# VectorE's comparison of a weight chunk placed directly behind its scaling

## What was changed

VectorE's comparison of a chunk moves from behind the maximum of the pair's third tile to directly behind the scaling, ahead of that tile. GpSimd's wait for the comparison moves from its third operation on a chunk to its first, where it takes the place of the wait for the scales.

```diff
     def difference(chain, b):
-        chain.eng.wait_ge(scale_ready, b + 1)
+        chain.eng.wait_ge(over_ready, b + 1)
         chain.link(nc.gpsimd.tensor_tensor(w_dif[:], w_scale[:, b % 2], w_abs[:, b % MAG_BUFS], ALU.subtract))
         chain.link(nc.gpsimd.tensor_tensor(w_dif[:], w_abs[:, b % MAG_BUFS], w_dif[:], ALU.add))
 
     def signed(chain, b):
-        chain.eng.wait_ge(over_ready, b + 1)
         chain.eng.wait_ge(signs_ready, 2 * b + 2)
         chain.link(nc.gpsimd.tensor_tensor(w_dif[:], w_dif[:], w_over[:, b % 2], ALU.mult))
         nc.gpsimd.tensor_tensor(result(b), w_dif[:], w_sgn[:, b % MAG_BUFS], ALU.mult).then_inc(hat_ready, 1)
@@ maxima(u) @@
                 if (u, i) in SUM_AT:
                     quantise["scales"](dve, SUM_AT[u, i], bank_of("sum", SUM_AT[u, i], 0))
+                    quantise["over_half"](dve, SUM_AT[u, i])
                 dve.wait_ge(s_done, UNIT * u + i + 1)
...
                                                accum_out=row_max[:, u % 2, T * s + qt:T * s + qt + 1]).then_inc(s_maxed, 1)
-                if (u, i) in SUM_AT:
-                    quantise["over_half"](dve, SUM_AT[u, i])
```

## What the kernel has to compute

```python
def attn(h):                                   # 32 heads of 8, S = 512
    q, k, v = (split_heads(h @ w.T) for w in (wq, wk, wv))
    scores = q @ k.T / sqrt(8) + rel_bias      # rel_bias[q, k] depends on k - q, clipped at 63
    return merge_heads(softmax(scores) @ v) @ wo.T

def ternary_quant(w, g=64):
    w = w.astype(bfloat16); w_g = w.reshape(-1, g)
    scale = clip(mean(abs(w_g), axis=-1, keepdims=True), 1e-8, None)
    q = clip(round(w_g / scale), -1, 1)
    w_hat = (q * scale).reshape(w.shape)
    return w + stop_gradient(w_hat - w)

def ffn(h):                                    # 256 -> 2 x 1024 -> 256
    gate, up = split(h @ ternary_quant(w_gate_up).T)
    return rms_norm(silu(gate) * up) @ ternary_quant(w_proj).T

x = x + attn(layernorm(x))
x = x + ffn(layernorm(x))
```

## Where the time went without the edit

| | |
|---|---|
| Time, median of 3 runs | 223.68 us (223.6 to 226.74) |
| Span of the profiled execution, slowest core (core 2) | 220.4 us (its own time is not recorded; the 8 cores span 215.2 to 220.4 us) |
| TensorE matmul busy | 185.5 us (84%) |
| VectorE busy | 153.6 us (70%) |
| ScalarE busy | 108.2 us (49%) |
| GpSimd busy | 98.2 us (45%) |
| Chain that ended last | TensorE 56%, VectorE 22%, ScalarE 8%, DMA 7% |
| Line 739 (VectorE, bias and maximum), 128 times | 85.7 us, 713 ns each |
| Line 321 (VectorE, comparison), 12 times | 15.1 us, 1260 ns each |
| Lines 326, 327, 332, 333 (GpSimd), 12 times each | 1160, 1209, 1373 ns for the first three |

### One profiled run, no edit

The page is one execution under the profiler, slowest core; times in us unless marked ns, Lnnn a source line. Parts: engine busy times, 40 slices in busy tenths (PEclk is TensorE's granted clock), DMA queues, the critical chain, the costliest instruction groups (busy, mean ns, idle before and its releaser), DMA issues.

```text
span 220.4 us, 3908 instructions; the slowest of 8 cores (215.2 to 220.4 us)
## 1 busy us (share of the span) xinstructions
PE 185.5 (84%) x1366; PEld 78.7 (36%) x1379; DVE 153.6 (70%) x399; ACT 108.2 (49%) x171; POOL 98.2 (45%) x163
## 2 busy tenths in 40 slices
PE   2589598848979969889889889989699976999993
PEld 0454342211222212223222222223122244888882
DVE  0878599966787886898898899888800579622421
ACT  3023310217345844676677677655588743453340
POOL 4414001320198785588696686677300003343341
PEclk9999879975888985999999999999999999999999
DMA  6542440377032262151041130100101000000101
GB/s 124 141 28 63 134 160 1 93 222 237 1 99 97 74 188 73 42 184 48 8 141 37 47 113 25 49 28 0 54 22 49 27 0 0 3 1 0 52 0 48
DMA packets 8209, 14.94 MB, mean 68 GB/s; under 512 B 1428, under 2 KB 4605, under 8 KB 8189
## 3 DMA queue, kind: packets, MB, share of 16 engines
q1 hardware_dynamic: 6445, 10.37, 16.1%
q0 software_dynamic: 944, 3.41, 5.1%
q10 hardware_dynamic: 800, 0.91, 1.8%
HBM read 10.65 MB, written 3.93 MB: 66 GB/s over the span
## 4 chain that ended last, share of the span: by engine, by line
PE 56%; DVE 22%; ACT 8%; DMA 7%; issue 4%; ACTq 1%; POOL 1%; POOLq 0%; DVEq 0%
DVE ps L739 12%; PE ps L868 12%; PE ps L838 10%; PE ps L818 8%; PE ps L1174 6%; PE ps L1187 6%; PE ps L847 5%; DVE w_over L321 4%; ACT probs L778 3%; DMA eyes<-in_eyes 3%; DMA q_op<-max_rows 2%; PE ps L607 2%; PE ps L859 1%; DVE row_max L739 1%; PE ps L823 1%
## 5 line engine op out<-in xcount | busy, mean ns | idle before, releaser
L739 DVE CUSTOM_DVE_ANT_0 ps<-ps,toep 128x512 f32<-128x512 f32 x128 | 85.7, 713 | 18.7 <-PE ps L818 18.3
L778 ACT ACTIVATE probs<-ps 128x1024 f32<-128x1024 f32 x64 | 64.8, 1022 | 38.0 <-PE ps L847 37.8
L818 PE MATMUL ps<-k_op,q_op 72*128 72x512 bf16 x128 | 50.7, 406 | 1.4 <-DVE row_max L739 1.0
L838 PE MATMUL ps<-q_op,k_op 123*128 123x512 bf16 x128 | 40.7, 401 | 3.5 <-DMA q_op<-max_rows 2.1
L868 PE MATMUL ps<-probs,v_st 128*16 128x512 f32 x256 | 36.4, 634 | 0.4 <-ACT probs L778 0.4
L818 PEld LDWEIGHTS ps<-k_op,q_op 72*128 72x128 bf16 x128 | 12.3, 99 | 46.1 <-DVE row_max L739 29.4
L709 POOL CAST max_parts<-row_max 128x8 bf16<-128x8 f32 x16 | 3.0, 189 | 55.0 <-DVE row_max L739 55.0
L847 PE MATMUL ps<-near_t,hot 96*32 96x160 bf16 (+2 forms) x512 | 21.3, 239 | 0.7 <-issue 0.5
L739 DVE DVE_READ_ACCUMULATOR2_ANT row_max<- 128x1 f32 x128 | 17.9, 140 | 0.0
L1046 DVE TENSOR_TENSOR probs<-probs,ps 128x256 f32<-128x256 f32 x16 | 6.7, 420 | 15.3 <-PE ps L1174 13.4
L1174 PE MATMUL ps<-xnT,w_guT 128*128 128x256 f16 x128 | 16.4, 273 | 0.7 <-ACT xnT L1097 0.7
(11 more groups left out here) (112 smaller groups left out, 224.3 us busy)
## 6 DMA issues: line engine op xcount, KB each, us to landing
q_op<-parts_scr SPq DMA_DIRECT2D x24, 96.0 KB
w_raw<-in_w_gu POOLq DMA_DIRECT2D x4, 512.0 KB, 5.3
k_op<-parts_scr SPq DMA_DIRECT2D x21, 96.0 KB
ctx_scr<-ctx_sb SPq DMA_DIRECT2D x7, 256.0 KB, 2.0
parts_scr<-split SPq DMA_DIRECT2D x3, 384.0 KB, 5.9
w_raw<-in_w_p POOLq DMA_DIRECT2D x2, 512.0 KB, 5.2
wqk<-in_wqk_t SPq DMA_DIRECT2D x1, 512.0 KB, 7.3
out<-probs SPq DMA_DIRECT2D x4, 128.0 KB, 1.8
```

The source lines that it names most:

```text
L739: nc.vector.tensor_tensor_reduce(out=ps[:, bank, :], in0=ps[:, bank, :], in1=toep[:, P * qt:P * qt + S][:, ::-1], scale=1.0, scalar=-3.0e3 ...
L778: nc.scalar.activation(probs[:, kt % 2, 2 * pair:2 * pair + 2, :], ps[:, bank:bank + 2, :], ACT.Exp).then_inc(exp_done, 1)
L818: nc.tensor.matmul(ps[:, bank_of("tile", u, i), :], q_op[0:QK_ROWS, head, P * qt:P * qt + P], k_op[0:QK_ROWS, head, :], start=True, stop=T ...
L838: last = nc.tensor.matmul(ps[:, SHIFT_BANK + 2 * pair + s, :], k_op[0:ALL_ROWS, head, P * kt:P * kt + P], q_op[0:ALL_ROWS, head, :], start ...
```

## On the chip

Faster: a run takes 0.85% less time than it did.

The changed kernel takes 221.66 us (median of 15 runs) against 223.69 us for the kernel before (15 runs). The ratio is 0.9915, with a 95% interval of 0.9888 to 0.9941: 0.85% faster, or 1.9 us. That is clear of the noise and well inside 2%. In some runs of every kernel here the cores of one die show a lower granted clock (near 0.83) and the time is some per cent longer; all ratios leave these runs out.

A forecast was written before the change was run, and what follows sets the result against it. TensorE and VectorE were taken to bound the weight-quantising stage by turns. Settled pairs' 3.2 us less early pairs' 0.9 us gave 2.3 us saved, so 221.4 us, range 219.3 to 224.3 us; within 2%: 0.84.

The forecast's parts named there:

- GpSimd's new wait costs nothing: Quantising stage: GpSimd's split of the maxima, ahead of a chunk, already waits for all tiles behind the comparison; cost nothing.
- The settled comparison falls from 1.49 us to about 0.85 us: Settled head pair: comparison starts near 111.70 instead of 112.16, ends near 112.5; 0.6 us saved, 0.5 us net.
- TensorE's idle 0.73 us: Settled pair, before the turn at line 823: TensorE waits 0.73 us for its bank; the 0.5 us gain fits in.
- The 0.1 us for standing still until the scales are written: Settled pair: 0.1 us taken off the comparison's 0.6 us saving, leaving 0.5 us.
- Six or seven such pairs, 3.2 us: At least six of twelve comparisons at or above the median; six or seven times 0.5 us make 3.2 us.
- Two early pairs: Early pairs: the moved comparison meets a GpSimd operation; two such pairs take back about 0.9 us.
- the one with a comparison of 0.80 us: Early pair, comparison at 70.78: behind its scaling it would meet GpSimd's operation of 69.87 to 71.02, losing up to 0.6 us.
- The way to the other side: Comparison misses the 0.25 us margin, waits out GpSimd's next operation, costs 1.9 us; ten times 0.4 us gives about 227.5 us.
- The sum, 2.3 us: Whole kernel: 3.2 us from settled pairs less about 0.9 us from early pairs, 2.3 us saved.

## Review

### Why the prediction was right, and where it missed

The change made the kernel 0.85% faster (221.66 us against 223.69 us), and the forecast was 221.4 us. The main cause: in six of the twelve chunks (five on three of the eight cores) VectorE's comparison no longer has to sit out most of a GpSimd operation. It lasts 0.74 us instead of 1.49 us, TensorE gets its PSUM bank earlier, and a head pair takes 7.37 us instead of 7.96 us. Three of the chunks ahead of them lose part of that gain again, because a load that GpSimd issues there puts its operation in the comparison's way. With the comparison left in its old place and GpSimd cleared out of its way, it took 0.69 us and the pair 7.15 us; with it in its new place and GpSimd put in its way, 1.43 us and 8.06 us. So the length comes from the meeting with GpSimd, and from neither the place nor the work.

The Trainium skill, page "SBUF — State Buffer", section "🔬 SBUF: two separate sides", states such a rule: of a GpSimd operation that reads SBUF and a VectorE operation with two SBUF inputs, the one that starts first has the shared port pair for its whole instruction. The traces agree that the later one waits for the end of the earlier one. Every held-up comparison, on all cores of all seven kernels traced, ended 0.53 to 0.57 us behind the end of the GpSimd operation that it had met. It takes 0.69 us where it meets none, so it loses some 0.14 us less than the whole rest of that operation. In the other direction, the GpSimd operation that started during the comparison of a settled pair took 1.48 or 1.49 us instead of 1.16 us. The scaling, whose tensor input comes from PSUM, took 685 to 691 ns in all twelve chunks of the kernel before (core 2), though GpSimd was in an operation during most of them.

Step by step:

- *GpSimd's new wait costs nothing.* Right. With the comparison moved and the wait left as it was, comparisons and pair length were those of the whole change; with the wait moved alone they were those of the kernel before, on a core with a mean granted clock of 0.94.
- *The settled comparison falls from 1.49 us to about 0.85 us, and the pair gains 0.5 us, all of it within TensorE's idle 0.73 us.* Right in mechanism and a little low: 0.74 us and 0.59 us. The comparison was expected to end 0.6 to 0.7 us after GpSimd's operation and ends 0.54 us after it. The 0.1 us for standing still until the scales are written was 0.03 us (scaling over at 113.17, comparison started at 113.20).
- *Six or seven such pairs, 3.2 us.* Six on five of the cores, 3.5 us, and five on the other three, 2.9 us.
- *Two early pairs (pairs are counted from 0) take back 0.9 us, and the one with a comparison of 0.80 us would lose up to 0.6 us.* This is the step that failed, though its sum was of the right order. That pair, pair 5, lost next to nothing: 0.75 to 0.80 us after, 0.69 to 0.80 us before on six cores and 1.62 and 1.63 us on the other two. Three others lost on core 4, and much the same elsewhere: pairs 4, 7 and 8 went from 0.94, 0.83 and 0.77 us to 1.61, 1.65 and 1.59 us, while pair 6 won 0.71 us, together a loss of 1.7 us (1.4 us as a mean of the cores). The prediction had carried the clock times of the kernel before over to the changed one, but every pair ahead of a given one moves too. What does hold is the order of events in a pair: the load that GpSimd issues ahead of a chunk takes 0.72 to 0.79 us and sets its first operation 0.1 us ahead of the comparison. With three of these issues put behind the chunk, the three comparisons took 0.85, 0.82 and 0.82 us and the kernel came to 0.9758 of before.
- *The way to the other side: the comparison arrives behind the start of GpSimd's next operation and costs 1.9 us.* The price was set too high: in none of the traces did a comparison take more than 1.68 us. In the settled pairs the margin was 113.47 - 113.20 = 0.27 us, as forecast at 0.25 us, and it held in all but one: in pair 9 of cores 3, 4 and 5 VectorE came later and the comparison took 1.34 to 1.40 us. It did not repeat in the next pair, since each pair starts GpSimd and VectorE anew from the same maximum.
- *The sum, 2.3 us.* 1.9 us measured. At full clock, 3.5 us were won (0.59 us in each of six pairs) and 1.65 us lost; the gain had been forecast 0.3 us too low and the loss 0.75 us too low, and the two misses partly cancel. The sum had no term for the granted clock, and by the traces that is worth more than the whole gain: in one execution of the changed kernel the cores took between 85.2 and 90.3 us from pair 3's scaling to pair 14's (counted from 0), though their comparisons differ by more than 0.05 us in one pair alone. So the closeness of 221.4 to 221.66 us is partly luck.

### What to carry to other kernels

When an instruction has two durations, look at what another engine is doing when the long one starts and at what it ends with; if its end keeps a fixed distance to another engine's end, it is waiting inside its own span, and no list of waits will show it (the profile gives 0.0 us of idle time ahead of the comparisons). Such a wait can be cured by timing alone, without less work: a start 0.5 us earlier in the pair halved this instruction. The same timing has to hold in every round of the loop, so list first which rounds have an extra piece (here a load issue of 0.79 us) in the other engine's program; with three of them put behind the chunk the ratio to before was 0.9758 instead of 0.9915.

### What the runs showed of the hardware

A short standstill of TensorE can be followed by a fall of its granted clock that costs more than the standstill. In pair 8 of the changed kernel the long comparison leaves TensorE idle ahead of a score tile, on core 4:

```profile
97.70 0.39 PE L816 MATMUL ps<-k_op,q_op 72*128 72x512 bf16 x1 [1.03 <-DVE row_max L739]
...
98.35 0.23 PE L821 MATMUL ps<-id_neg,max_parts 128*24 128x128 bf16 x1 [0.26 <-DVE row_max L739]
```

What follows, in stretches of 1 us (length; TensorE busy us and matmuls; granted clock; share and GB/s of DMA), on core 4:

```profile
97.00:98.00 1.00, 0.30 (x1) 1.00 0.51 193
98.00:99.00 1.00, 0.74 (x4) 1.00 0.44 145
99.00:100.00 1.00, 1.00 (x14) 0.80 0.25 48
100.00:101.00 1.00, 1.00 (x8) 0.50 0.19 72
101.00:102.00 1.00, 1.00 (x6) 0.50 0.19 51
102.00:103.00 1.00, 1.00 (x3) 0.50 0.01 4
103.00:104.00 1.00, 1.00 (x13) 1.00 0.00 0
```

and on core 2, where the same pause lies 2.3 us earlier:

```profile
95.00:96.00 1.00, 0.39 (x1) 1.00 0.52 205
96.00:97.00 1.00, 0.98 (x6) 1.00 0.39 125
97.00:98.00 1.00, 1.00 (x17) 1.00 0.24 63
98.00:99.00 1.00, 1.00 (x8) 1.00 0.23 87
```

On core 4 the granted clock falls to 0.50, the lower of its two levels (1.2 of 2.4 GHz), after TensorE is busy again, and stays there for over 3 us; on core 2 it stays at 1.00. The way from pair 8's scaling to pair 9's is 104.51 - 94.67 = 9.84 us on core 4 and 100.56 - 92.34 = 8.22 us on core 2: 1.6 us for a fall of the clock that came on three of the eight cores (3, 4 and 5) in this execution. In pair 4, where TensorE's pause ahead of a score tile was 1.35 us on core 2 and 1.46 us on core 4, the way to the next scaling was 8.23 us on core 2 at a granted clock of 1.00, and 10.27 or 10.28 us at 0.67 or 0.68 on cores 1, 3, 4 and 5. The Trainium skill, page "TensorE: Matmul & The Clock Gate", section "What's actually happening", says that the stretch in which activity is judged runs free of the kernel's own start; that the same pause lowers the clock on one core and not on another agrees with it, and no run here shows it directly.

Since the time is that of the slowest core, such a fall on any one core counts. Between 60 and 110 us the mean granted clock was 0.90 on four cores of the changed kernel and 1.00 on the others; it was 0.90 on one, 0.94 on one and 0.97 on six cores of the kernel before, and 0.97 or 1.00 on all eight of the kernel with the three loads issued later, in which TensorE's pause in pair 8 was 0.26 us instead of 1.03 us. From pair 3's scaling to pair 14's the slowest core took 92.2 us before the change, 90.3 us after it and 85.4 us with the loads later; the mean of the cores was 89.6, 87.7 and 84.3 us. Of the last step of 3.4 us, 2.2 us are found at full clock too, and some 1.2 us go with the clock. That would explain why the kernel with the later loads gained more than its shorter comparisons. These are one execution of each kernel, and no run changed the pauses alone, so that the shorter pauses are what kept the clock up is argued, not shown.
